# New set-up order for a top-k cross-attention and gated recurrence kernel: one semaphore per input, a warmed TensorE, the first two tiles as a pair, first scores in pieces, value rows by ScalarE, norm statistics eight tiles ahead

### Which function is being tuned?

```python
# x (4, 1024, 256), ctx (4, 77, 256); 16 heads of 16
q = layernorm(x) @ wq.T + wq_b;  k = ctx @ wk.T + wk_b;  v = ctx @ wv.T + wv_b
scores = einsum('bhqd,bhkd->bhqk', q, k) / sqrt(16)      # masked keys: lowest value
vals, idx = top_k(scores, 64)                            # the others: lowest value
attn = softmax(kept scores) @ v @ wo.T + wo_b
x = x + tanh(g_xattn) * attn
y = layernorm(x)
# recurrence over the first axis b, at each of 1024 positions
f = sigmoid(y[b] @ wf.T + c @ uf.T + bf);  i = sigmoid(y[b] @ wi.T + c @ ui.T + bi)
g = tanh(y[b] @ wc.T + c @ uc.T + bc);     c = f * c + i * g
h = tanh(y @ wo2.T + c_final @ uo.T + bo)
out = x + tanh(g_ffn) * h
```

### What does the change do?

- Each input has a semaphore of its own, and the order of the loads changes. The key weights and the value weights come apart, the first two tiles of `x` are loaded from ScalarE's queue, and later tiles wait only for the load four before.
- TensorE runs nine products of zeros before its first real work.
- The slots before 0 are gone. Their work is written out per engine, with tiles 0 and 1 normalised, turned and projected as a pair. Norm statistics run eight tiles ahead (five before) and keep a column per tile; the inverse deviation becomes four GpSimd operations of one group of tiles in place of three of one tile.
- Scores of tile 0 are copied in three pieces, and VectorE takes the minimum and adds its negative by piece, where GpSimd did the addition.
- VectorE lays out the keys of all four batch rows (GpSimd did three of them), ScalarE the value rows (VectorE did), and GpSimd makes `tgbo`.
- The low parts of the gate weights are made half in slot 2 and half in slot 3, each ahead of the addition for the next tile, and the high parts in slots 0 and 1.

```diff
-FIRST, LAST = -3, IT + 1
+FIRST, LAST = 0, IT + 1
+
+LN1_GROUPS = ((0, 2), (2, 4), (4, 8)) + tuple((s, s + 1) for s in range(8, T))
+AHEAD = 8
+WARM = 9
+FIRST_PIECES = ((2, 12, H), (0, 0, HB), (1, HB, 2 * HB))
+
+
+def ln1_group(s):
+
+    return next(n for n, (lo, hi) in enumerate(LN1_GROUPS) if lo <= s < hi)
+
...
-        st1, mv1, ve1, rs1 = sb("st1", [P, 6]), sb("mv1", [P, 2]), sb("ve1", [P, 1]), sb("rs1", [P, 1])
-        nm1, nm2 = sb("nm1", [P, 1]), sb("nm2", [P, 1])
+        st1, mv1, ve1, rs1 = sb("st1", [P, 2, 6]), sb("mv1", [P, T, 2]), sb("ve1", [P, T]), sb("rs1", [P, T])
+        nm1, nm2 = sb("nm1", [P, T]), sb("nm2", [P, 1])
+        warm = sb("warm", [P, 4 * P], BF16)
...
             sp.dma_start(ctx_in, ctxT.rearrange("(k p) n -> p k n", p=P)).then_inc(ctx_come, 16)
-            sp.dma_start(wkv, w_attn[0:2].rearrange("a (k p) n -> p a k n", p=P)).then_inc(ctx_come, 16)
-            sp.dma_start(col[:], cols.rearrange("p (a k) -> p a k", k=KD)).then_inc(w_in, 16)
-            sp.dma_start(gcol[:], gates).then_inc(w_in, 16)
-
...
-            load(0)
-            sp.dma_start(mask8, mask.rearrange("p (b n) -> p b n", b=B)).then_inc(w_in, 16)
-            sp.dma_start(brow[:], brows).then_inc(w_in, 16)
-            sp.dma_start(wa[:, 0], w_attn[2].rearrange("(k p) n -> p k n", p=P)).then_inc(wqo_come, 16)
+            sp.dma_start(wkv[:, 0], w_attn[0].rearrange("(k p) n -> p k n", p=P)).then_inc(ctx_come, 16)
+            sp.dma_start(col[:], cols.rearrange("p (a k) -> p a k", k=KD)).then_inc(col_come, 16)
+            sp.dma_start(mask8, mask.rearrange("p (b n) -> p b n", b=B)).then_inc(mask_come, 16)
+            sp.dma_start(wa[:, 0], w_attn[2].rearrange("(k p) n -> p k n", p=P)).then_inc(wq_come, 16)
+            sp.dma_start(wkv[:, 1], w_attn[1].rearrange("(k p) n -> p k n", p=P)).then_inc(wv_come, 16)
+            load(sp, 1)
+            sp.dma_start(gcol[:], gates).then_inc(row_come, 16)
+            sp.dma_start(brow[:], brows).then_inc(row_come, 16)
+            load(sp, 2)
+            load(sp, 3)
+            sp.dma_start(wf, w_ffn.rearrange("a (k p) n -> p a k n", p=P)).then_inc(ffn_come, 16)
             for at, n, first in HEAD_RUNS:
                 for h in range(at, at + n, 2):
                     row, k = h % HC * DH, h // HC
                     sp.dma_start(wa[row:row + 2 * DH, 1, k, :],
...
-            sp.wait_ge(x_in, 16)
-            load(1)
-            sp.dma_start(wf, w_ffn.rearrange("a (k p) n -> p a k n", p=P)).then_inc(ffn_come, 16)
-            with sp.Fori(2, IT) as i:
-                hold(sp, held, x_in, 16 * i)
-                load(i)
+                                 w_attn[3, (first + h - at) * DH:(first + h - at + 2) * DH, :]).then_inc(wo_come, 16)
+            for i in range(4, IT):
+                load(sp, i)
...
-            for c in range(KC):
-                h0, nh = chunk_heads(c)
-                ones = vbd[:, :, c, :].rearrange("p b (h d) -> p b h d", d=DH + 1)[:, :, 0:nh, DH]
-                nc.gpsimd.tensor_copy(ones, hmask[:, c:c + 1, h0:h0 + nh].broadcast_to([P, B, nh])
-                                      ).then_inc(pool_set, 1)
-            pool.wait_ge(dve_set, 6)
+            def ones():
+
+                for c in range(KC):
+                    h0, nh = chunk_heads(c)
+                    one = vbd[:, :, c, :].rearrange("p b (h d) -> p b h d", d=DH + 1)[:, :, 0:nh, DH]
+                    nc.gpsimd.tensor_copy(one, hmask[:, c:c + 1, h0:h0 + nh].broadcast_to([P, B, nh])
+                                          ).then_inc(pool_set, 1)
...
+            def weights_low(ns):
+
+                for n in ns:
+                    pool.wait_ge(wfh_in, n + 1)
+                    nc.gpsimd.tensor_tensor(wfl[:, n], wf[:, n], wfh[:, n].bitcast(F32), ALU.subtract
+                                            ).then_inc(wfl_in, 1)
+
+            def first_deviations(n):
+
+                lo, hi = LN1_GROUPS[n]
+                pool.wait_ge(ln1_var, hi)
+                nc.gpsimd.tensor_scalar(ve1[:, lo:hi], mv1[:, lo:hi, 1], EPS, None, ALU.add).then_inc(ln1_eps, 1)
+                pool.wait_ge(ln1_eps, n + 1)
+                nc.gpsimd.tensor_tensor(rs1[:, lo:hi], ve1[:, lo:hi], minus_half[:].broadcast_to([P, hi - lo]),
+                                        ALU.pow).then_inc(rs1_in, 1)
+                pool.wait_ge(rs1_in, n + 1)
+                nc.gpsimd.tensor_tensor(nm1[:, lo:hi], mv1[:, lo:hi, 0], rs1[:, lo:hi], ALU.mult).then_inc(ln1_nm, 1)
+                pool.wait_ge(ln1_nm, n + 1)
+                nc.gpsimd.tensor_scalar(nm1[:, lo:hi], nm1[:, lo:hi], -1.0, None, ALU.mult).then_inc(rstd1, 1)
+
+            def add_bias(s):
+
+                pool.wait_ge(xhat_in, s + 1)
+                nc.gpsimd.tensor_tensor(xres[:, s], xres[:, s], tgbo[:], ALU.add).then_inc(biased, 1)
...
-                if there(t + 4):
-                    inverse_deviation(t + 4, mv1, ve1, rs1, nm1, ln1_var, ln1_eps, rs1_in, rstd1, xhat_in)
+                if t + AHEAD - 1 in range(AHEAD, T):
+                    first_deviations(ln1_group(t + AHEAD - 1))
...
+                if t == 2:
+                    weights_low(range(4))
+                if t == 3:
+                    weights_low(range(4, 8))
...
                 if there(t + 3):
-                    s = t + 3
-                    hold(pool, held, xhat_in, s + 1)
-                    nc.gpsimd.tensor_tensor(xres[:, bass.ds(s, 1), :], xres[:, bass.ds(s, 1), :],
-                                            tgbo[:].rearrange("p (o d) -> p o d", o=1), ALU.add
-                                            ).then_inc(biased, 1)
+                    add_bias(t + 3)
...
-                if u == 1 and slot_is(i, -1):
-
-                    pool.wait_ge(keys_sb, KD)
-                    for b in range(1, B):
-                        for m in range(KD):
-                            c0, c1 = KEY_COLS[m]
-                            nc.gpsimd.tensor_tensor(kbd[:, b, c0:c1],
-                                                    keysT[:, m, b:b + 1, :].broadcast_to([P, c1 - c0, NK]),
-                                                    kmask[:, c0:c1].rearrange("p (h o) -> p h o", o=1)
-                                                    .broadcast_to([P, c1 - c0, NK]), ALU.mult).then_inc(kbd_set, 1)
-                if u == 1 and slot_is(i, 0):
-
-                    for n in range(8):
-                        pool.wait_ge(wfh_in, n + 1)
...
+            first_deviations(0)
+            ones()
+            first_deviations(1)
+            pool.wait_ge(row_come, 32)
+            pool.wait_ge(act_set, 1)
+            nc.gpsimd.tensor_scalar(tgbo[:], brow[:, 1], tg[:, 0:1], None, ALU.mult).then_inc(pool_set, 1)
+            pool.wait_ge(pool_set, 13 + KC)
+            for s in range(2):
+                add_bias(s)
+            first_deviations(2)
+            add_bias(2)
             pipeline(pool, slot, FIRST, LAST, BEGIN, END)
...
-            dve.wait_ge(w_in, 64)
+            def spread(s):
+
+                dve.wait_ge(x_in[s // 2 % 4], 16 * (s // 8 + 1))
+                at_least(dve, ln1_var, s - 1)
+                nc.vector.bn_stats(st1[:, s % 2], xres[:, s]).then_inc(ln1_stat, 1)
+
+            def variance(s):
+
+                dve.wait_ge(ln1_stat, s + 1)
+                nc.vector.bn_aggr(mv1[:, s], st1[:, s % 2]).then_inc(ln1_var, 1)
+
+            def set_up_keys(b):
+
+                dve.wait_ge(pool_set, 12)
+                for m in range(KD):
+                    dve.wait_ge(keys_sb, m + 1)
+                    c0, c1 = KEY_COLS[m]
+                    nc.vector.tensor_tensor(kbd[:, b, c0:c1], keysT[:, m, b:b + 1, :].broadcast_to([P, c1 - c0, NK]),
+                                            kmask[:, c0:c1].rearrange("p (h o) -> p h o", o=1)
+                                            .broadcast_to([P, c1 - c0, NK]), ALU.mult).then_inc(kbd_set, 1)
+
+            def set_up_state():
...
+                dve.wait_ge(row_come, 32)
+                dve.wait_ge(vals_ps, b // 2 + 1)
+                for at, n, first in HEAD_RUNS:
+                    done = nc.vector.tensor_tensor(
+                        vals[:, b:b + 2, at * DH:(at + n) * DH],
+                        setup_banks[b // 2][0:NK, 0:2 * D].rearrange("p (b d) -> p b d", b=2)
+                        [:, :, first * DH:(first + n) * DH],
+                        brow[0:NK, 0:1, first * DH:(first + n) * DH].broadcast_to([NK, 2, n * DH]), ALU.add)
+                done.then_inc(vals_sb, 1)
...
+            def least(n):
+
+                a, h0, h1 = FIRST_PIECES[n]
+                dve.wait_ge(raw0_in, n + 1)
+                nc.vector.tensor_reduce(negmin[:, 0, h0:h1], neg[:, 0, h0:h1], AX.X, ALU.min, negate=True
+                                        ).then_inc(min0_in, 1)
+
+            def from_least(n):
+
+                a, h0, h1 = FIRST_PIECES[n]
+                dve.wait_ge(min0_in, n + 1)
```

(217 more changed lines are left out.)

126 lines of the change are left out of this document (34 added, 92 removed).

### Where does the old version spend its time?

How to read it: one execution, slowest core, us unless ns; L and a number is a source line. 1 busy time by engine, 2 the same in 40 slices (tenths; PEclk the granted TensorE clock), 3 DMA queues, 4 the chain that set the end, 5 groups by cost and what they waited for, 6 DMA issues and landing times.

```text
span 525.7 us, 12113 instructions
## 1 busy us (share of the span) xinstructions
PE 450.8 (86%) x3260; PEld 390.0 (74%) x3260; DVE 486.0 (92%) x3397; ACT 301.5 (57%) x607; POOL 335.8 (64%) x448
## 2 busy tenths in 40 slices
PE   5766577998989898989899998989898989699860
PEld 3435456787979797878788887878797979599860
DVE  2799699999999999999999999999999999984677
ACT  2354455576665656565766665657666565537452
POOL 4683844467675857677676767676767574726754
PEclk9985778999999999999999999999999999989995
DMA  8542100000000000000000000000000000000224
GB/s 239 160 100 81 41 1 1 2 2 2 1 2 2 2 1 2 2 1 2 2 2 2 1 2 2 1 2 1 2 2 1 1 2 2 2 0 1 82 80 160
DMA packets 12866, 13.05 MB, mean 25 GB/s; under 512 B 1152, under 2 KB 12672, under 8 KB 12800
## 3 DMA queue, kind: packets, MB, share of 16 engines
q1 hardware_dynamic: 12800, 12.29, 7.8%
HBM read 8.10 MB, written 4.19 MB: 23 GB/s over the span
## 4 chain that ended last, share of the span: by engine, by line
DVE 81%; POOL 6%; PE 4%; issue 4%; ACT 2%; DMA 1%; SPq 1%; DVEq 0%; POOLq 0%; ACTq 0%
DVE top L509 26%; DVE neg L515 20%; DVE kept L515 19%; DVE negmin L548 8%; PE g_ps L920 2%; DVE st L535 2%; POOL wfl L392 2%; DVE xres L616 2%; DMA brow<-brows_dram 1%; DVE rden L564 1%; DVE mv L585 1%; POOL ve L334 1%; POOL rs L337 1%; PE s_ps L920 1%; DVE st L570 1%
## 5 line engine op out<-in xcount | busy, mean ns | idle before, releaser
L509 DVE MAX8 top<-neg 128x8 f32<-128x77 f32 x1024 | 149.2, 225 | 0.0
L515 DVE MATCH_REPLACE8 neg<-top,neg 128x77 f32<-128x77 f32 x512 | 107.8, 224 | 0.0
L515 DVE MATCH_REPLACE8 kept<-top,neg 128x77 f32<-128x77 f32 x512 | 106.9, 225 | 0.0
L367 POOL TENSOR_TENSOR neg<-neg,negmin 128x1232 f32<-128x1232 f32 x32 | 72.0, 2249 | 14.9 <-DVE negmin L548 14.9
L1038 PEld LDWEIGHTS c_ps<-vbd,probT 128*128 128x128 f32 (+1 forms) x640 | 76.1, 196 | 0.0
L1038 PE MATMUL c_ps<-vbd,probT 128*128 128x51 f32 (+2 forms) x640 | 76.1, 276 | 0.0
L663 ACT ACTIVATE probT<-pt_ps,escale 128x512 f32<-128x512 f32 x64 | 44.6, 698 | 36.3 <-PE pt_ps L882 36.2
L882 PE MATMUL pt_ps<-ident,kept 128*128 128x128 f32 x320 | 50.9, 288 | 9.2 <-ACT kept L718 5.7
L334 POOL TENSOR_SCALAR ve<-mv 128x1 f32<-128x1 f32 x64 | 16.8, 262 | 64.8 <-DVE mv L540 55.6
L969 PE MATMUL s_ps<-kbd,qT 64*128 64x154 f32 (+2 forms) x320 | 57.5, 407 | 0.0
L345 POOL TENSOR_TENSOR xres<-xres,attn 128x256 f32<-128x256 f32 x32 | 23.6, 736 | 52.1 <-ACT attn L713 52.1
(11 more groups left out here) (168 smaller groups left out, 1202.8 us busy)
## 6 DMA issues: line engine op xcount, KB each, us to landing
xres<-x_dram SPq DMA_DIRECT2D x16, 256.0 KB, 2.7
out_dram<-xres SPq DMA_DIRECT2D x16, 256.0 KB, 2.2
hpre<-w_ffn_dram SPq DMA_DIRECT2D x1, 2048.0 KB, 8.8
hpre<-w_attn_dram SPq DMA_DIRECT2D x1, 512.0 KB, 4.4
brow<-brows_dram SPq DMA_DIRECT2D x1, 384.0 KB, 5.0
hpre<-ctxT_dram SPq DMA_DIRECT2D x1, 308.0 KB, 3.0
wa<-w_attn_dram SPq DMA_DIRECT2D x1, 256.0 KB, 3.9
wa<-w_attn_dram SPq DMA_DIRECT2D x8, 32.0 KB, 3.0
```

Source lines behind the costliest of these rows:

```text
L367: nc.gpsimd.tensor_tensor(neg[:, v], neg[:, v], negmin[:, v].rearrange("p (h o) -> p h o", o=1) .broadcast_to([P, H, NK]), ALU.add).then_i ...
L509: done = nc.vector.max(top[:, h], neg[:, u, h])
L515: done = nc.vector.match_replace(dst[:, u, h], top[:, h], neg[:, u, h], -BIG)
```

### How fast was the old version?

| | value |
|---|---|
| time, median of 3 runs | 527.92 us (526.85 to 528.37) |
| profiled execution: its own time, and its span | 527.38 us, 525.7 us |
| VectorE (DVE) busy | 486.0 us, 92% |
| TensorE (PE) busy | 450.8 us, 86% |
| GpSimd (POOL) busy | 335.8 us, 64% |
| ScalarE (ACT) busy | 301.5 us, 57% |
| chain that ended last, share on DVE | 81% |

### Faster or slower?

Run time went down by 0.67%.

The changed kernel took 524.01 us (median of 4 runs, 523.69 to 524.34), the kernel before 527.67 us beside it: a ratio of 0.9933, 95% interval 0.9916 to 0.9949. It is faster by 3.7 us, where 8.5 us were forecast, and 0.5 us outside the upper end of the range. The profiled execution has a span of 522.3 us, 525.7 us before.

The account below looks back on a forecast made before the run. VectorE was taken to bound the kernel wherever tiles run. Gains of 4.3 us (start), 2.9 us (idle time) and 1.3 us (work) summed to 8.5 us, giving 519.4 us, between 516 and 523.5.

Parts of the forecast that it names:

- an earlier start of tile 0: Set-up: VectorE starts the largest-eight search of tile 0 at about 22.8 us instead of 27.05 us, 4.3 us gained.
- 2.9 us of idle time: Slots 2 and 3: splitting the low weights removes VectorE's 3.94 us wait, 1 us of idle time left, 2.9 us gained.
- 1.3 us of work: Slots: the statistics of three tiles leave VectorE's work there, 1.3 us gained.
- 15.3 us of VectorE work: Set-up: VectorE's work before the first search, with layouts, addition and statistics added, value rows and bias product removed.
- x at 4.5 us: Set-up: the first x tiles were estimated to land near 4.5 us.
- 3 us of waits: Set-up: VectorE's waits for keys, deviations and the value bias were estimated to cost another 3 us.
- VectorE's own work sets the start: Set-up: VectorE, not the chain through TensorE and ScalarE, sets the start, at about 22.8 us.
- The 1 us left for the two slots with low weights: Slots 2 and 3: each half of the low weights costs 4.9 us before the addition, leaving 1 us idle.
- statistics of three more tiles: Set-up: they add about 1.5 us of VectorE work; leaving the slots, they gain 1.3 us there.
- the tail: End of the kernel: taken as untouched by the change, so no gain or loss was counted there.
- The strongest counter-story: Set-up and slots 2, 3: late value bias and layouts hold the first search until 31 us, plus stalls; 528.5 us; slower 0.03.
- two stalls of 2 us: Slots 2 and 3, in the counter-story: the halved low weights stall each slot by 2 us.

Follow-up runs that it names:

- second comparison: The unchanged changed kernel measured once more against the kernel before: 522.59 us against 528.16 us, ratio 0.991.
- second profile: Profile of the changed kernel, nothing altered, from its later comparison with the kernel before: span 519.9 us, measured time 522.59 us.

### Why was the prediction wrong in size and right in direction?

The forecast was 519.4 us (516 to 523.5), as the sum of 4.3 us from an earlier start of tile 0, 2.9 us of idle time and 1.3 us of work; 524.01 us were measured. Faster was right, and so was the frame: VectorE is busy 348.75 of 350 us from 100 to 450 us, so only its start, its idle time and its work count. All three terms of the sum were too large.

**Main cause of the measured gain.** Two things made the kernel faster, and they are about equal: the low weights split over slots 2 and 3, and the earlier start of tile 0. With the split alone in the kernel before, the time was 524.47 us against 527.26 us, 2.8 us less, because VectorE's wait of 3.94 us for the residual went. With the split alone undone in the changed kernel, the time was 525.37 us against 528.18 us, also 2.8 us less, with that wait back at 3.9 us and the first search at 23.92 us. In the changed kernel the start of VectorE's first search moved from 27.05 to 24.31 us. The two together, 5.6 us, are what the changed kernel gained in its second comparison (522.59 us against 528.16 us); in the first a new wait of 1.89 us ate part of it. How the gain at the start divides over the separate semaphores, the pair and the rest is not shown.

**The start, forecast 4.3 us earlier, measured 2.74 us.** The prediction took 15.3 us of VectorE work, x at 4.5 us and 3 us of waits. The work was 16.0 us, x landed at 4.94 us, and the waits behind it came to 3.6 us (24.31 less 4.94, less the 15.7 us of work after it). That VectorE's own work sets the start was right: with the keys of three batch rows moved to GpSimd the first search started at 21.95 us, in spite of a key projection slower by 2.1 us than in the changed kernel beside it, which started at 23.56 us; the times were 518.86 and 522.59 us. ScalarE's table load, which slid behind the wait for the keys, looked like a culprit and is none: moved ahead, it left the start at 23.55 us, against 23.56 us with the same key projection of 2.35 us, because the deviations of the first pair are ready only at 8.77 us.

**The idle time, forecast 2.9 us less, measured 1.3 us.** This was the largest miss, by a little. The 1 us left for the two slots with low weights was right: 0.41 and 0.37 us. What the prediction lacked was a wait of 1.89 us in slot 1 for the scores of tile 2. Eight value rows, passed back and forth between TensorE and ScalarE, now stand ahead of those scores in slot 0, and TensorE ran there at its lower level after 5.6 us without work: the scores of tile 1 took 3.08 us and the query projection 3.78 us. The same kernel in another profile had the projection at 2.00 us, no such wait, and a span of 519.9 us in place of 522.3 us, 0.75 us of which is an earlier start. With all value rows made before slot 0 the wait was absent though the projection took 3.78 us. Nor is it set by these two alone: with three batch rows of keys on GpSimd the projection took 3.78 us with the same eight value rows behind it, and the wait was 0.45 us; there the scores of tile 1 started 0.85 us after the first search in place of 1.43 us and took 2.06 us. In the first comparison the four times of the changed kernel were 523.69 to 524.34 us; in the second comparison two of four were below 522 us, and the median of 522.59 us lies inside the forecast range. So about 1.9 of the 4.6 us between forecast and measurement is this wait. Which executions have it was seen only in the profiled ones.

The granted clock was 0.55 from 30 to 35 us in the profile with the wait (0.50, the 1.2 GHz level, over the projection itself) and 1.00 in the one without. The Trainium skill, page "TensorE: Matmul & The Clock Gate", section "The HAM clock gate", says that the array runs at one of two levels by its recent activity, and that how many early matmuls run at the lower one differs between runs of one kernel. The traces agree in kind: one kernel had its projection at either level, and with the same nine products of zeros ahead, eight matmuls of the key projection took 2.35, 3.08 and 4.48 us. For the key projection they agree by duration only: the granted clock reads 1.00 there in every profile.

**The work, forecast 1.3 us less, measured 0.2 us.** The step was that statistics of three more tiles cost the set-up 1.5 us and give back 1.3 us in the slots. They cost 0.54 us per tile in the set-up, but a slot with them is only 0.15 us longer than one without (13.85 against 13.70 us). The first of the two instructions stands between a reciprocal and the multiplication that needs it and fills a gap there: the multiplication starts 0.50 us after the reciprocal with it, 0.35 us without. Between tiles 5 and 31 the changed kernel gained 0.2 us. With the statistics five tiles ahead again the first search started at 22.21 us and the span was 518.4 us (23.56 and 519.9 us in the changed kernel's second profile), and the time 520.08 us, a ratio of 0.9869 to the kernel before where the changed kernel had 0.991.

Another 0.5 us was lost in the tail, which the prediction took as untouched, from 3.90 us gained at tile 31 to 3.4 us of span. VectorE waits 1.11 us there for TensorE's last products and 0.46 us before, and has one wait of 0.46 us more in front of a state sum; why is not shown. The starts of the tiles give 0.95 us gained from tile 0 to tile 5, 0.3 us less than the waits do, which stays open too.

The strongest counter-story, a value bias that comes late behind the loads and holds the first search until 31 us, did not come: VectorE waited 0.57 us in front of it, for the value projection on TensorE. It was also priced wrongly: a start 3.95 us later, two stalls of 2 us in place of the 3.94 us, and 1.3 us of work less make about 530.6 us, not 528.5 us.

### What carries over to other kernels?

Work is not worth the same everywhere: before moving a small instruction out of a saturated loop, compare the length of a round with it and one without it, for it may be filling a gap there and stand bare in the set-up. When a set-up engine hands its queue to one that has slack, look at what stands behind that queue at the next stage; here the slack of ScalarE and TensorE in slot 0 was smaller than one change of clock level, 1.8 us in the query projection. Putting the work where engines were idle (keys on GpSimd from 20 us, half of the value rows ahead of slot 0, low weights three, three and two), together with statistics five tiles ahead, the table load and three high parts of the weights earlier, gave 517.36 us against 528.38 us, ratio 0.9794, with four times within 0.2 us.

### What did the hardware show that was not expected?

- A wait that belongs to one execution and not to the kernel: 1.89 us or none with the same instructions, by the level at which TensorE's clock happened to stand when the query projection began (granted 0.50 and 3.78 us, or 1.00 and 2.00 us).
- VectorE and GpSimd slow each other, most visibly where VectorE has two inputs in SBUF. Two additions on VectorE took 2.14 us with GpSimd's key layouts beside them and 1.18 us without; the layouts took 5.57 us, and 4.78 us beside VectorE's searches, which kept their 2.34 us for sixteen. In the changed kernel two bias additions on GpSimd took 3.76 us beside VectorE's key layouts, 0.72 us each in the kernel before. The Trainium skill, page "SBUF — State Buffer", section "SBUF: two separate sides", says that the two engines arbitrate for one port pair as an exclusive lock, which a VectorE operation with two SBUF inputs takes against GpSimd reads. The traces agree for these pairs, but not only such pairs were slowed: in the kernel before, a one-column operation of GpSimd took 2.02 us at 15.40 us, beside VectorE's copies, and 0.23 us elsewhere.
- Nine products of zeros shortened the key projection behind them in most executions, not in all: it took 2.35 us in eight of thirteen profiles, 2.56 to 3.08 us in four and 4.48 us in one, and 3.73, 4.47 and 4.48 us in the three with none. The granted clock reads 1.00 over it in all of them, so that the clock is the cause is argued from the durations and not shown.
